# The distance stage's normalised image: a copy in PSUM banks as ScalarE's source

### Which function is being tuned?

```python
def _L0_conv_ref(x, W):                       # x: normalised over channels, (16, 128, 28, 28)
    P = patches(x, 3, 3, stride 1, pad 1)     # (16, 1152, 784)
    Wc = W.reshape(128, 1152)
    neg_l1 = -sum_k |Wc[f, k] - P[b, k, t]|   # an L1 distance in place of a product
    out = neg_l2 + stop_gradient(neg_l1 - neg_l2)   # its value is neg_l1
...
x = x + _L0_conv_ref(_ln_c(x), L0_conv_W)     # the stage of this change
t = t + spectral_layer(_ln_t(t))              # starts with transforms of the filters phi * sigma**0.25
x = x + _L1_conv_ref(_ln_c(x), ...)
t = t + expert_layer(_ln_t(t))
```

### What was edited?

In VectorE's stream, the scaling of bank 0 into `hat` moves from the start of the spectral stage to step 52 of the distance stage, and `hat` now lies in an unused part of the `spread` tensor. The four `fp` banks are allocated as one tensor. At step 56 ScalarE copies the normalised image (128x1568) into these banks, and from step 57 its tiles read the copy; before that, and on VectorE throughout, the tiles read the image in SBUF. The planner's `ACT_TILE` goes from 1.45 to 1.42: ScalarE gets 492 tiles where it had 488, and 388 where it had 385 from step 57 on.

```diff
-ACT_TILE, DVE_TILE, DVE_MERGE = 1.45, 0.93, 1.70
+ACT_TILE, DVE_TILE, DVE_MERGE = 1.42, 0.93, 1.70
...
+IMAGE_STEP = EDGES_STEP + 4
...
-        def image(t):
+        def image(t, source=None):
+            source = z[:, :, 1:1 + T] if source is None else source
+            return source.rearrange("p b (h w) -> p b h w", w=W)[
                 :, :, t.rows.start + t.dy - 1:t.rows.stop + t.dy - 1, t.cols.start + t.dx - 1:t.cols.stop + t.dx - 1]
+        z_bank = fps[:].rearrange("p q c -> p (q c)")[:, 0:B * T].rearrange("p (b t) -> p b t", b=B)
...
+                if n == IMAGE_STEP:
+                    act.wait_ge(constants_taken, 2)
+                    act.wait_ge(hat_ok, 1)
+                    act.activation(z_bank, z[:, :, 1:1 + T], ACT.Copy).then_inc(image_ok, 1)
                 if n >= SLOT_SETS:
                     act.wait_ge(set_free, n - SLOT_SETS + 1)
+                if n == IMAGE_STEP + 1:
+                    act.wait_ge(image_ok, 1)
                 for g, t in enumerate(tiles):
                     if t.on_act:
-                        act.activation(placed(n, g, t), image(t), ACT.Relu, bias=neg[:, t.j, t.tap, g:g + 1]).then_inc(act_tile, 1)
+                        source = z_bank if n > IMAGE_STEP else None
+                        act.activation(placed(n, g, t), image(t, source), ACT.Relu, bias=neg[:, t.j, t.tap, g:g + 1]).then_inc(act_tile, 1)
...
+                if n == EDGES_STEP:
+                    dve.wait_ge(strip_used, PN)
+                    dve.tensor_scalar(hat, fp[0][:, 0:NF], sig[:, 0:1], None, ALU.mult).then_inc(hat_ok, 1)
...
 def spectral_forward(...):
-        hat = m.sb("hat", [128, NF])
...
             for k in range(B):
-                if k == 1:
-                    pe.wait_ge(hat_taken, 1)
...
-            act.wait_ge(hat_taken, 1)
-            act.activation(hpart[:, 0], hat[:], ACT.Copy).then_inc(hats_cut, 1)
+            act.activation(hpart[:, 0], hat, ACT.Copy).then_inc(hats_cut, 1)
...
-            dve.tensor_scalar(hat[:], fp[0][:, 0:NF], sig[:, 0:1], None, ALU.mult).then_inc(hat_taken, 1)
...
 def build(nc, dram):
-        fp = fp_mem.banks("fp", QUARTERS)
+        fps = fp_mem.psum("fp", QUARTERS)
+        hat = spread[:, 2 * STRIPS:3 * STRIPS].rearrange("p r c -> p (r c)")[:, 0:NF]
```

More of the change, by code:

```diff
@@ L269, in dve_invert, with layer0_distance @@
         dve.reciprocal(self.sd, self.sd).then_inc(self.rs_ok, 1)
-def layer0_distance(nc, dram, const, gates, x, fp, parts_stored):
+def layer0_distance(nc, dram, const, gates, x, fps, hat, parts_stored):
     wts, hard, sig = gates["wts"], gates["hard"], gates["sig"]
+    fp = [fps[:, i] for i in range(QUARTERS)]
     with ExitStack() as ctx:
@@ L317, in layer0_distance @@
         strip_in = m.sems("strip_in0 strip_in1")
-        strip_used, edges_ok = m.sems("strip_used edges_ok")
+        strip_used, edges_ok, hat_ok, image_ok = m.sems("strip_used edges_ok hat_ok image_ok")
         EDGES_DONE = 9
@@ L321, in layer0_distance @@
         FILTERS = {FILTER_STEP + FILTER_EVERY * i: i for i in range(PN)}
-        def image(t):
-            return z[:, :, 1:1 + T].rearrange("p b (h w) -> p b h w", w=W)[
+        def image(t, source=None):
+            source = z[:, :, 1:1 + T] if source is None else source
+            return source.rearrange("p b (h w) -> p b h w", w=W)[
                 :, :, t.rows.start + t.dy - 1:t.rows.stop + t.dy - 1, t.cols.start + t.dx - 1:t.cols.stop + t.dx - 1]
+        z_bank = fps[:].rearrange("p q c -> p (q c)")[:, 0:B * T].rearrange("p (b t) -> p b t", b=B)
         def tile(n, g):
@@ L639, in chunk_table, with spectral_forward @@
     return tab[:, first:first + CHUNK_QUADS[n]]
-def spectral_forward(nc, dram, const, gates, sp_, mat, mat_in, tab, tab_out, x, fp, parts_stored):
+def spectral_forward(nc, dram, const, gates, sp_, mat, mat_in, tab, tab_out, x, fp, hat, parts_stored):
     PAD = N_LAG - 1
@@ L665, in spectral_forward @@
         fwd = [turned, fp]
-        dft_in, mu_in, hat_taken, hats_cut, hats_left, hats_stored, hats_in, step, muw_ok = m.sems(
-            "dft_in mu_in hat_taken hats_cut hats_left hats_stored hats_in step muw_ok")
+        dft_in, mu_in, hats_cut, hats_left, hats_stored, hats_in, step, muw_ok = m.sems(
+            "dft_in mu_in hats_cut hats_left hats_stored hats_in step muw_ok")
         turn_ok, turn_taken, ar_ok, ar_masked, fwd_ok, re_ok, im_ok, padded = m.sems(
@@ L746, in _ @@
                 act.wait_ge(hats_left, part)
-                act.activation(hpart[:, part], hat[:], ACT.Copy).then_inc(hats_cut, 1)
+                act.activation(hpart[:, part], hat, ACT.Copy).then_inc(hats_cut, 1)
             norm.act_roots(act)
@@ L780, in _ @@
                 dve.wait_ge(hats_cut, part + 1)
-                dve.tensor_tensor(hat[:], hat[:], hpart[:, part], ALU.subtract).then_inc(hats_left, 1)
+                dve.tensor_tensor(hat, hat, hpart[:, part], ALU.subtract).then_inc(hats_left, 1)
             norm.dve_invert(dve)
@@ L1457, in build @@
         gates = {"wts": m.sb("wts", [128, N_OPT]), "hard": m.sb("hard", [128, N_OPT]), "sig": m.sb("sig", [128, 1])}
-        fp = fp_mem.banks("fp", QUARTERS)
-        layer0_distance(nc, dram, const, gates, x, fp, parts_stored)
+        fps = fp_mem.psum("fp", QUARTERS)
+        hat = spread[:, 2 * STRIPS:3 * STRIPS].rearrange("p r c -> p (r c)")[:, 0:NF]
+        layer0_distance(nc, dram, const, gates, x, fps, hat, parts_stored)
         mat = m.sb("mat", [128, 2, C, C], BF16)
@@ L1476, in build @@
             tab_out = m.sem("tab_out")
-            spectral_forward(nc, dram, const, gates, sp_, mat, mat_in, tab, tab_out, x, fp, parts_stored)
+            spectral_forward(nc, dram, const, gates, sp_, mat, mat_in, tab, tab_out, x, [fps[:, i] for i in range(QUARTERS)], hat, parts_stored)
             fp_ctx.close()
```

### Where does the old version spend its time?

The page is one execution under the profiler, slowest core; times in us unless marked ns, Lnnn a source line. Parts: engine busy times, 40 slices in busy tenths (PEclk is TensorE's granted clock), DMA queues, the critical chain, the costliest instruction groups (busy, mean ns, idle before and its releaser), DMA issues. The chain is left out here.

```text
span 1154.7 us, 28566 instructions; the slowest of 8 cores (1147.5 to 1154.7 us)
## 1 busy us (share of the span) xinstructions
PE 1091.4 (95%) x12897; PEld 586.7 (51%) x12897; DVE 906.3 (78%) x1117; ACT 875.9 (76%) x832; POOL 17.5 (2%) x121
## 2 busy tenths in 40 slices
PE   6998999999999999999999999959999999989896
PEld 4544656554554543545543555435555555545542
DVE  5999999899999999999999999843766666603221
ACT  5998999999999999999999999922656555500210
POOL 1000000000000000000000000000000000200010
PEclk8998999999999999999999999989999999989998
DMA  6000003000003000001100000079211111259995
GB/s 170 2 23 23 2 1 102 2 1 2 2 2 92 12 1 2 2 2 45 58 2 2 2 1 4 27 203 249 103 30 32 33 32 33 67 134 329 343 321 212
DMA packets 27139, 78.04 MB, mean 68 GB/s; under 512 B 4094, under 2 KB 13248, under 8 KB 24920
## 3 DMA queue, kind: packets, MB, share of 16 engines
q1 hardware_dynamic: 24922, 72.21, 20.9%
q10 hardware_dynamic: 1648, 3.20, 1.0%
q0 software_dynamic: 448, 0.80, 0.3%
HBM read 66.75 MB, written 9.44 MB: 66 GB/s over the span
## 5 line engine op out<-in xcount | busy, mean ns | idle before, releaser
L631 PE MATMUL a_acc<-a_diff,a_selectors 128*32 128x378 f32 (+3 forms) x8704 | 700.8, 481 | 22.6 <-ACT a_diff L408 17.6
L408 ACT ACTIVATE a_diff<-a_z,a_neg 128x1512 f32<-128x1512 f32 (+2 forms) x488 | 707.1, 1551 | 11.4 <-PE a_acc L631 7.1
L631 PEld LDWEIGHTS a_acc<-a_diff,a_selectors 128*32 128x32 f32 x8704 | 363.6, 110 | 357.7 <-issue 220.1
L543 DVE TENSOR_SCALAR a_diff<-a_z,a_w 128x1458 f32<-128x1458 f32 (+2 forms) x536 | 496.7, 991 | 16.5 <-PE a_acc L631 15.5
L948 PEld LDWEIGHTS bm_gp<-h_hats,k_mat 128*128 128x128 bf16 x2048 | 92.6, 97 | 77.1 <-ACT h_gf L1041 37.5
L555 DVE SCALAR_TENSOR_TENSOR a_diff<-a_z,a_w,a_diff 128x1512 f32<-128x1512 f32 x64 | 114.7, 1792 | 1.0
L948 PE MATMUL bm_gp<-h_hats,k_mat 128*128 128x96 bf16 (+1 forms) x2048 | 112.2, 206 | 1.6 <-PEq L649 1.5
L1041 ACT ACTIVATE bm_gf<-bm_gp 128x384 f32<-128x384 f32 (+1 forms) x128 | 58.1, 496 | 47.1 <-PE bm_gp L948 46.9
L1009 DVE COPY h_gf<-bm_gp 128x384 f32<-128x384 f32 (+1 forms) x128 | 66.4, 561 | 32.8 <-PE bm_gp L948 32.7
L1009 DVE COPY bm_gf<-bm_gp 128x384 f32<-128x384 f32 (+1 forms) x128 | 66.7, 561 | 29.3 <-PE bm_gp L948 29.1
L1041 ACT ACTIVATE h_gf<-bm_gp 128x384 f32<-128x384 f32 (+1 forms) x128 | 56.7, 495 | 37.3 <-PE bm_gp L948 37.3
(11 more groups left out here) (225 smaller groups left out, 435.1 us busy)
## 6 DMA issues: line engine op xcount, KB each, us to landing
k_w1a<-in_w SPq DMA_DIRECT2D x10, 2048.0 KB, 21.1
a_cand<-in_mat SPq DMA_DIRECT2D x4, 2048.0 KB, 14.4
k_mat<-in_w SPq DMA_DIRECT2D x4, 2048.0 KB, 46.0
k_mat<-scratch_mat_parts SPq DMA_DIRECT2D x12, 512.0 KB, 29.8
scratch_mat_parts<-a_mpart SPq DMA_DIRECT2D x4, 768.0 KB, 5.3
scratch_utab<-h_gf SPq DMA_DIRECT2D x5, 576.0 KB, 9.3
bm_uc<-scratch_utab SPq DMA_DIRECT2D x5, 576.0 KB, 4.3
k_mat<-in_idft SPq DMA_DIRECT2D x2, 1274.0 KB
```

The source lines that it names most:

```text
L408: act.activation(placed(n, g, t), image(t), ACT.Relu, bias=neg[:, t.j, t.tap, g:g + 1]).then_inc(act_tile, 1)
L543: dve.tensor_scalar(placed(n, g, t), image(t), scalar, None, ALU.max).then_inc(dve_tile, 1)
L631: mm = pe.matmul(to, selectors[:, t.j * PER_GROUP:(t.j + 1) * PER_GROUP], at, start=(n == 0), stop=(n == STEPS - 1), skip_group_check=True)
```

### What were the times without the change?

| | |
|---|---|
| time, median of 3 runs | 1155.96 us (1155.4 to 1313.23) |
| profiled execution, span of its slowest core | 1154.7 us (cores: 1147.5 to 1154.7) |
| PE busy | 1091.4 us (95%) |
| DVE busy | 906.3 us (78%) |
| ACT busy | 875.9 us (76%) |
| ACT tiles of the distance stage (L408) | x488, 707.1 us busy, mean 1551 ns of one |
| DVE single tiles (L543) | x536, 496.7 us busy, mean 991 ns |
| PE matmuls of the stage (L631) | x8704, 700.8 us busy |
| the stage's steps | about 23 to 754 us of the span |

### Did it help?

New time over old: 0.9917, so faster.

The changed kernel took 1144.85 us in the median of four runs, beside 1155.96 us before. The ratio to the kernel before is 0.9917, with a 95% interval of 0.9898 to 0.9936: on 1155.96 us that is 9.6 us faster (7.4 to 11.8 us). The two medians themselves differ by 11.1 us, which lies in that interval. One of the four runs of the changed kernel (1272.66 us), in which one die ran at a lower clock, is left out of the ratio, and so are such runs of the kernel before. The time lies in the forecast range; the gain is larger than the 6 us forecast.

The account below looks back on a forecast made before the run. ScalarE was taken to set the pace from 238 us on. Tiles -12.8, three more tiles +4.3 and copy +1.5 gave -7.0 us; with waits and moved scaling about -6 us net, so 1150 us, range 1141 to 1159.

Parts of the forecast that it names:

- its rival: Distance stage: the 33 ns lie in latency neighbouring tiles already hide; spacing stays 1.44 us, +6 us, 1162 us; no separate chance.
- The pace of ScalarE: Distance stage, 238 to 750 us: ScalarE sets the pace, busy 511.2 of 512 us, VectorE 495.1.
- The saving of a tile: ScalarE's 388 tiles reading PSUM instead of SBUF: about 33 ns each in the spacing, -12.8 us.
- The gain lost to waits: Distance stage: VectorE's 17 us slack is partly waiting for TensorE's free sets; about 1 to 2 us of gain becomes waits.
- The costs: ScalarE: three more tiles from step 57 on at 1.44 us, +4.3 us; copy of the image, +1.5 us.
- The moved scaling: Start of the spectral stage: moving bank 0's scaling out gives back at most the half microsecond of a 128x392 operation.

### Why was the prediction right in its mechanism and short in its size?

**The main cause.** ScalarE sets the pace of the distance stage from about 238 us on, and each of its 388 tiles from step 57 on is complete 38 ns sooner after its neighbour when it reads PSUM: 1412 ns instead of 1450 ns at 128x1512. That is worth 10.9 us; with the source put back alone, the kernel took 1156.59 us (ratio 1.0011) instead of 1144.85 us (0.9917). The prediction named this engine, this mechanism and this direction, and its rival, that the saving lies in latency which neighbouring tiles hide and the kernel ends at 1162 us, is refuted by the same numbers.

**The pace of ScalarE: right.** In the stretch from 238 us ScalarE is busy 511.2 of 512 us before and 497.9 of the 499.0 us up to its last tile after.

**The saving of a tile: right in kind, mis-sized.** 33 ns was taken from two plain copies, one of 384 elements out of PSUM and one of 392 out of SBUF, corrected by a slope. The tiles showed 38 ns by completions and 45 to 46 ns by starts, so 14.7 us instead of 12.8. Durations of single instructions would have misled after the change: the 388 tiles have a mean of 2458 ns. The assumption that it is a fixed cost, there at 1512 elements as at 384, was borne out: in a kernel with tiles cut into halves, a half of 756 elements saved 44 ns by starts and 33 ns by completions, and a whole of 1512 elements 46 and 36 ns.

The Trainium skill, page "Advanced Engine Details and Errata", section "TRN2 Errata", states that the latency of SBUF or PSUM shows as a bubble between instructions and that ScalarE is closer to PSUM. By that rule the trace agrees: a saving of 44 to 46 ns from start to start at 729 elements as at 1568.

**The gain lost to waits: mis-sized too.** 1 to 2 us was forecast. With the same split of the tiles, ScalarE's waits from step 57 on (what its starts lie further apart than back to back) are 5.0 us where the tiles read SBUF and 8.4 us where they read PSUM, so the source lost 3.4 us to waits. Against the kernel before it is 6.5 to 8.4 us, which is 1.9 us, but only because the copy of the image and the new split had already brought the waits down to 5.0 us. Less the waits, the source was forecast at about -11.3 us and measured at -10.9 us. That these agree is in part luck: the tiles saved 1.9 us more than forecast, and the waits took about as much more.

**The costs: the step that failed.** The prediction charged three more ScalarE tiles at 1.44 us (+4.3) and the copy of the image (+1.5), together +5.8 us, less half a microsecond from the moved scaling, so +5.3 us. Measured with the copy, the scaling and the new split but every tile reading SBUF, all that isn't the source costs 1.3 us (ratio 1.0011, interval 1.0002 to 1.0021). Since the other two misses cancel, these 4 us are what lies between the -6 us forecast and the -9.6 us measured. There were two mistakes in them.

- It priced the split by a count. ScalarE got four tiles more in the whole stage, but only 44 of the largest shape instead of 76, so from step 57 on its work grew by 2.6 us and not by 4.3. The first 57 steps, where VectorE is the tighter engine, became 1.9 us shorter. With the SBUF source, the new split costs 1.5 to 2.0 us in all. (With the PSUM source the kernel took 1143.19 us at the old split, 1.7 us less than at the new one; the intervals overlap.)
- It put the copy on the path. The copy (1.47 us) stands at step 56, before a stretch in which ScalarE waits for free tiles now and then. With only the copy, the moved scaling and the new allocation added, the tiles after the copy began 2.1 us later, ScalarE's waits from there on shrank by 2.1 us, and the stage took 734.6 us as before. Here a cost ahead of waits was paid out of the waits.

**The moved scaling: too small to see.** Half a microsecond was forecast. The copy and the scaling together give a ratio of 0.9994 (0.9983 to 1.0005); no run has the scaling alone, so its own share stays open.

Net, source -10.9 us, waits already in it, and the rest +1.3 us make -9.6 us. One kernel between the two gives both terms, so they must add up; the traces show the same two steps in the stage, from 734.6 us over 736.1 to 724.4 us.

### What carries over to other kernels?

Where ScalarE is the limit with instructions back to back, look at where its input comes from: here PSUM in place of SBUF was worth a fixed 33 to 39 ns for each instruction, by ends, so count instructions, not bytes; spare PSUM banks can hold a reused input. Price a change by the distance between neighbours, and not by the duration of one. Before a cost is added to the sum, look whether waits stand behind it, and when a planner moves work between engines compare the work by shape, not the number of pieces.

### What did the runs show that was not expected?

The durations of ScalarE's tiles grow while it runs from PSUM without a wait. By shape, in two stretches of the changed kernel (core 3; mean ns of one is the second number after the bar), first 177 to 260 us:

```profile
L421 ACT ACTIVATE a_diff<-s_fp,a_neg 128x1512 f32<-128x1512 f32 x29 | 41.8, 1540 | 1.9 <-PE a_acc L647 1.8
```

and then 640 to 735 us:

```profile
L421 ACT ACTIVATE a_diff<-s_fp,a_neg 128x1512 f32<-128x1512 f32 x33 | 57.1, 3594 | 0.0
...
L403 ACT ACTIVATE a_mpart<-a_ab 128x1024 bf16<-128x1024 f32 x2 | 6.2, 3114 | 0.0
```

Starts come every 1404 ns and ends every 1412 ns, so each tile adds 8 ns, up to 3814 ns for the last one; an instruction that reads SBUF in between, as the `a_mpart` copy, inherits the length. A real wait takes it away: a tile of 128x1512 at 194.19 us had 1597 ns, and after an idle time of 0.43 us the next one, of 128x1458, had 1481 ns, as many as such a tile has at the start. The recorded ends are likely real, since the copies of the finished sums, which wait for TensorE's last matmuls, follow the last tile's end by about the same time in both kernels with the new split (4.6 us from PSUM, 4.4 us from SBUF), although the last tile lasts 3.8 us in the one and 1.5 us in the other. So ScalarE's last results came over 2 us later after their start; this is the difference between 46 ns by starts and 38 ns by ends. What holds the results back, and why a stretch of tiles from SBUF takes back only 2 to 3 ns a tile, stays open; no run here was made to tell.

The distance between ScalarE's tiles was also steadier than thought: from SBUF, 80% of the distances after a 128x1512 tile lie between 1446 and 1456 ns. For such an instruction the Trainium skill, page "ScalarE: Activation LUTs", section "What ACT_TABLE_LOAD costs", gives about 280 ns plus 0.833 ns an element where the bias is a pointer, less an overlap of about 93 ns between neighbours: an estimate by that page of 1447 ns, with which the 1450 ns from SBUF agree; the tiles from PSUM, at 1404 to 1412 ns, are below it.
